# One uniform order of work for the iterations of a fused attention and expert kernel

**Profile.** How to read it: one execution, slowest core, us unless ns; L and a number is a source line. 1 busy time by engine, 2 the same in 40 slices (tenths; PEclk the granted TensorE clock), 3 DMA queues, 4 the chain that set the end, 5 groups by cost and what they waited for, 6 DMA issues and landing times.

```text
span 1854.2 us, 33274 instructions
## 1 busy us (share of the span) xinstructions
PE 1732.7 (93%) x8750; PEld 1448.1 (78%) x8750; DVE 1300.1 (70%) x4027; ACT 810.6 (44%) x1950; POOL 842.1 (45%) x1221
## 2 busy tenths in 40 slices
PE   8999989999999899989999999999998999888983
PEld 7888878887888788878887788778887777776772
DVE  5566468876887688868786788678867876653355
ACT  4444344434443445444553445444543443333444
POOL 6775355525553244333434333333333233665564
PEclk9999999999999999999999999999999999999997
DMA  9655455645555666676665666566666548444688
GB/s 326 232 213 196 171 185 189 192 151 199 177 186 168 214 205 205 199 241 217 211 199 194 197 231 209 185 192 228 209 217 225 176 169 315 147 141 142 246 308 328
DMA packets 195148, 386.41 MB, mean 208 GB/s; under 512 B 27328, under 2 KB 98144, under 8 KB 184480
## 3 DMA queue, kind: packets, MB, share of 16 engines
q1 hardware_dynamic: 176688, 344.53, 54.8%
q0 software_dynamic: 18288, 39.80, 6.9%
HBM read 261.64 MB, written 122.62 MB: 207 GB/s over the span
## 4 chain that ended last, share of the span: by engine, by line
PE 58%; DVE 17%; issue 11%; DMA 5%; ACT 4%; POOL 2%; SPq 1%; DVEq 1%; another core or an unknown queue 0%; ACTq 0%; POOLq 0%
PE psum L1607 16%; PE psum L1609 15%; PE psum L1608 15%; PE psum L1635 3%; ACT probs L1913 3%; PE psum L2496 2%; DVE probs L2057 2%; PE psum L2498 2%; PE psum L2497 2%; DVE pT_lo L2068 2%; DVE probs_blocks L2080 2%; DMA probs_strips<-probs_blocks 2%; DMA probs_moved<-probs_strips 1%; DVE route_product L700 1%; PE psum L376 1%
## 5 line engine op out<-in xcount | busy, mean ns | idle before, releaser
L1471 POOL TENSOR_SCALAR probs<-probs,row_inv 128x128 f32<-128x128 f32 (+3 forms) x512 | 292.5, 596 | 435.2 <-DVE row_inv L2065 434.3
L1913 ACT ACTIVATE probs<-probs,neg_max 128x512 f32<-128x512 f32 (+3 forms) x512 | 281.9, 553 | 296.0 <-DVE neg_max L2057 295.3
L1607 PE MATMUL psum<-xT_hi,w_hi 128*128 128x512 f32 x640 | 256.6, 401 | 16.4 <-DVE oT_lo L2068 16.0
L1609 PE MATMUL psum<-xT_hi,w_lo 128*128 128x512 f32 x640 | 250.7, 392 | 0.0
L1608 PE MATMUL psum<-xT_lo,w_hi 128*128 128x512 f32 x640 | 250.4, 391 | 0.0
L2057 DVE CUSTOM_DVE_ANT_0 probs<-psum,causal 128x512 f32<-128x512 f32 (+3 forms) x512 | 220.8, 485 | 27.2 <-issue 15.6
L1935 ACT ACTIVATE qT_hi<-psum 128x512 fp32r<-128x512 f32 x128 | 76.2, 596 | 284.6 <-PE psum L1609 282.0
L1607 PE MATMUL psum<-wo_hi,oT_hi 128*128 128x512 f32 x496 | 198.0, 399 | 2.1 <-DVE y_acc L2115 2.1
L1609 PE MATMUL psum<-wo_hi,oT_lo 128*128 128x512 f32 x496 | 194.7, 392 | 0.0
L1608 PE MATMUL psum<-wo_lo,oT_hi 128*128 128x512 f32 x496 | 194.4, 392 | 0.0
L1607 PE MATMUL psum<-kT_hi,qT_hi 128*128 128x512 f32 (+3 forms) x512 | 168.3, 329 | 17.3 <-DVE qT_lo L2101 17.3
(11 more groups left out here) (255 smaller groups left out, 4003.5 us busy)
## 6 DMA issues: line engine op xcount, KB each, us to landing
w_hi<-split_qk_weights SPq DMA_DIRECT2D x140, 256.0 KB, 5.8
w_lo<-split_qk_weights SPq DMA_DIRECT2D x140, 256.0 KB, 7.0
probs_strips<-probs_blocks SPq DMA_DIRECT2D x54, 640.0 KB
probs_moved<-probs_strips SPq DMA_DIRECT2D x216, 160.0 KB
wo_hi<-split_out_weights SPq DMA_DIRECT2D x27, 1024.0 KB
wo_lo<-split_out_weights SPq DMA_DIRECT2D x27, 1024.0 KB
expert_weights_hi_lo<-split_expert_weights SPq DMA_DIRECT2D x8, 2048.0 KB, 10.2
x_in<-in_L_attn_x_dram SPq DMA_DIRECT2D x8, 1024.0 KB, 6.1
```

Of the source, the lines that this page charges most:

```text
L1471: last = pool.tensor_scalar(p, p, row_inv[:, buf, i:i + 1], 1.0, ALU.mult, ALU.mult)
L1607: pe.matmul(dst, hi_s, hi_m, start=start, stop=False)
L1609: return pe.matmul(dst, lo_s, hi_m, start=False, stop=stop)
L1913: last = act.activation(probs[:, buf, a:a + w], probs[:, buf, a:a + w], ACT.Exp, bias=neg_max[:, buf, i:i + 1], scale=-1.0, accum_out=row_ ...
```

**Old kernel.**

- Time, median of 3 runs: 1856.01 us (1852.25 to 1860.41)
- The profiled execution: 1856.01 us, span 1854.2 us
- TensorE (PE) matmuls: 1732.7 us busy, 93% of the span
- VectorE (DVE): 1300.1 us, 70%
- ScalarE (ACT): 810.6 us, 44%
- GpSimd (POOL): 842.1 us, 45%
- Granted TensorE clock, mean: 0.986
- GpSimd subtraction at line 1489: 128 instructions, median 544 ns
- Chain that ended last: PE 58%, DVE 17%, issue 11%, DMA 5%, ACT 4%

**Reference program.**

```python
q, k, v = heads(x @ wq), heads(x @ wk), heads(x @ wv)      # 16, 4, 4 heads of 128
x = layernorm(x + causal_softmax(q @ k.T / sqrt(128)) @ v @ wo)
logits = clip(x @ gate_w.T, -50, 50)
top_w, top_idx = top_k(logits, 2)
rw = softmax(top_w)
deltas = softmax(expert_atom_weights) @ atoms
weighted = deltas * sigmoid(importance)
vals = einsum('tk,tks->ts', rw, weighted[top_idx])
out = x @ W.T + segment_sum((x[:, cols] * vals).T, rows).T
x = layernorm(x + out)
```

**Patch.** Seven things change, all within the attention part:

- GpSimd's `low_piece`: eight subtractions of 128x128 become one of 128x1024 through a strided view.
- TensorE, "first" moved iterations: the third value row goes behind the query of head 3, and the scores of head 3 go ahead of the fourth value row. ScalarE's copy of the third value row goes behind `moved_pT`.
- ScalarE and VectorE, "first" moved iterations: `qT(n + 2)` goes behind the exponentials and behind `turn_blocks`, as in the other moved iterations.
- VectorE: the route places of "first" and "group" iterations go from the start of the next iteration, behind its first maxima, to the end of their own, ahead of `add_rows`.
- VectorE: the route shares of those iterations go from ahead of `inverse(n + 4)` to behind it.
- VectorE, "batch" iterations with a route: dot products 3 and 4 go ahead of `inverse(n + 3)`, where number 2 is already, and number 5 goes right behind it; number 6 goes between the two low output halves. All four stood behind one or both of these halves.
- VectorE, the same iterations: the key's low half goes from behind dot product 5 to behind dot product 7.

```diff
--- before.py
+++ after.py
@@ -1484,10 +1484,8 @@
 
         def low_piece(b, g):
             wait_apart(pool, s_piece_hi, piece_number(b, g) + 1, s_passed)
-            raw = F.piece_raw[:].rearrange("p (r e) -> p e r", e=NE)
-            for e in range(NE):
-                last = pool.tensor_tensor(F.piece_lo[:, e], raw[:, e], F.piece_hi[:, e].bitcast(F32), ALU.subtract)
-            last.then_inc(s_piece_lo, 1)
+            pool.tensor_tensor(F.piece_lo[:], F.piece_raw[:].rearrange("p (r e) -> p e r", e=NE), F.piece_hi[:].bitcast(F32),
+                               ALU.subtract).then_inc(s_piece_lo, 1)
 
         def scatter(number):
 
@@ -1811,10 +1809,13 @@
             if kind == "end":
                 last_group(it, n, route)
                 return
-            if kind == "first":
+            if kind == "first" and not moved:
                 filler(2)
             pe.wait_ge(s_q_lo, n + 3)
             query(3, it, BANK_A)
+            if kind == "first" and moved:
+                filler(2)
+                scores(n + 3, 1)
             if kind == "batch" and not moved:
                 turn_x(b + 1, (0, 1), route)
             if kind == "batch" and moved:
@@ -1823,7 +1824,8 @@
                 filler(3)
             if kind == "batch" and not moved:
                 turn_x(b + 1, (2, 3), route)
-            scores(n + 3, 1)
+            if not (kind == "first" and moved):
+                scores(n + 3, 1)
             if kind == "batch" and moved:
                 turn_x(b + 1, (2, 3), route)
             key_first = is_key_first(kind, route)
@@ -1971,13 +1973,9 @@
         def iteration(b, g, it, kind, route, job):
             n = it * G
             moved = is_moved(kind, route)
-            if kind == "first" and moved:
+            exps(n + 1, 1)
+            if moved:
                 qT(n + 2, 0, BANK_A)
-                exps(n + 1, 1)
-            else:
-                exps(n + 1, 1)
-                if moved:
-                    qT(n + 2, 0, BANK_A)
             if kind == "first":
                 v(b, 0)
             if moved:
@@ -1992,13 +1990,14 @@
             pT(it, 1, kind, route)
             if not moved:
                 exps(n + 2, 0)
-            if kind == "first":
+            if kind == "first" and not moved:
                 v(b, 2)
             if kind != "end":
                 qT(n + 3, 1, BANK_A)
             if kind == "first":
                 if moved:
                     moved_pT(n, it, 0)
+                    v(b, 2)
                 v(b, 3)
             elif moved:
                 moved_pT(n, it, 0)
@@ -2148,15 +2147,9 @@
             key_first = is_key_first(kind, route)
             banks = banks_as(kind, route)
             maxima(n + 1, 1)
-            if early:
-                route_places(dve, R, tt - 1)
-            if kind == "first" and moved:
-                qT(n + 2, 0, BANK_A)
-                turn_blocks(n, it, 0)
-            elif moved:
+            if moved:
                 turn_blocks(n, it, 0)
                 qT(n + 2, 0, BANK_A)
-            if moved:
                 inverse(n + 1, 1)
             if not route and kind == "first":
                 split_entries(dve, N)
@@ -2234,16 +2227,16 @@
             if kind == "batch" and moved:
                 low_xT(dve, F, psum, b + 1, (2, 3), BANKS_PT[:2])
             if early and moved:
-                route_logits(dve, R, tt, (2,) if kind == "batch" else (3,), products)
+                route_logits(dve, R, tt, (2, 3) if kind == "batch" else (3,), products)
             if late and moved:
                 route_normalize(dve, R, tt)
                 route_logits(dve, R, tt, (0, 1, 2), products)
-            if route and kind != "batch":
+            if route:
                 route_logits(dve, R, tt, (4,) if early else (3,), products)
             for q in quads[1:2]:
                 equal_indices(dve, N, q)
             inverse(n + 3, 1)
-            if route and kind != "batch":
+            if route:
                 route_logits(dve, R, tt, (5,) if early else (4, 5), products)
             for q in quads[1:2]:
                 count_later(dve, N, upper, q)
@@ -2253,7 +2246,7 @@
             if kind == "end":
                 pT(n, 2, moved)
             if route:
-                route_logits(dve, R, tt, (3,) if kind == "batch" else (6,), products)
+                route_logits(dve, R, tt, (6,), products)
             for q in quads[2:3]:
                 equal_indices(dve, N, q)
             if kind == "end":
@@ -2261,14 +2254,11 @@
             oT(n, 0, 1, banks)
             if kind == "end":
                 pT(n, 3, moved)
-            if route and kind == "batch":
-                route_logits(dve, R, tt, (4, 5), products)
-                kT(it + 1)
             if route:
-                route_logits(dve, R, tt, (6, 7) if kind == "batch" else (7,), products)
+                route_logits(dve, R, tt, (7,), products)
             for q in quads[2:3]:
                 count_later(dve, N, upper, q)
-            if not key_first and kind != "end" and not route:
+            if not key_first and kind != "end":
                 kT(it + 1)
             if kind != "end" and not moved:
                 pT(n, 2, moved)
@@ -2296,8 +2286,6 @@
                 table_sums_high(dve, E, table)
             if job == "last" and g == 2:
                 table_experts(dve, E, table)
-            if moved and kind != "batch":
-                route_shares(dve, R, tt)
             if kind != "end":
                 inverse(n + 4, 0)
             else:
@@ -2318,7 +2306,9 @@
                 route_ranked(dve, R, tt, BANKS_PT[0])
 
             if moved and kind != "batch":
+                route_shares(dve, R, tt)
                 ranked()
+                route_places(dve, R, tt)
             if kind == "first" and route:
                 wait_apart(dve, s_seed, b + 1, s_passed)
             add_rows(it, 0, banks)
```

**After the run.** The edit cost 1.5% of the run time.

The changed kernel took 1884.32 us against 1857.84 us, a ratio of 1.0152 (95% interval 1.0121 to 1.0183): slower by 1.5%. The profiled execution's span grew from 1854.2 to 1878.6 us.

What follows compares the result with a forecast made beforehand. TensorE was taken to set the pace in the attention loops, so only its waits counted. Terms 20 + 6 - 9 = 17 us, cut to 13 us for slack, gave 1869 us, between 1850 and 1884 us.

Steps and rivals of the forecast that it cites:

- the discount for slack: Boundary term: slack may catch up part of a delay, so the summed 17 us was taken as 13 us.
- One subtraction instead of eight is hidden and worth nothing.: GpSimd's eight small subtractions become one: 1 or 2 us less GpSimd work in each of 16 iterations, hidden, worth nothing.
- TensorE waits for q's low half.: Attention loops: TensorE stands still only a few microseconds per batch, 2.7 us of them for q's low half.
- the places only change sides of the maxima: Ends of "first" and "group" iterations: VectorE's route places only swap sides with the maxima; no separate cost was given.
- The shares behind the reciprocal add 1.0 us at each of 20 boundaries, 20 us.: "First" and "group" ends: shares add about 1.4 us before maxima, transposes, q's low half; taken as 1.0 us each, +20 us.
- The order of the first iteration saves about 9 us.: "First" iteration: earlier query 3 and scores remove waits, -2.7 us, against +1.9 us for later q; together about -9 us.
- The price that it set against them: "First" iteration: q's low half follows block transposes (1.8 us) and late-starting exponentials, +1.9 us.
- The dot products ahead of the low output halves cost 6 us.: "Batch" iteration: three more 0.6 us dot products ahead of each low output half; +1 us in six batches, +6 us.

**Why the direction was right and the size too small.**

The kernel is slower because two parts of the change meet: the merged subtraction on GpSimd, one instruction of 3.05 us, now runs while VectorE does the small routing operations, which have moved to stand ahead of the addition that TensorE waits for. One of these operations, of 8 elements, takes 2.83 us there and ends with the subtraction, and TensorE waits for the addition twelve times, 2.7 to 2.9 us each. The changed kernel was 1.5% slower (1884.32 us against 1857.84 us). With the subtraction split into eight again the loss was 0.6% (1865.54 us), with the routing order put back and the subtraction still merged there was a gain of 1.0% (1838.20 us), and the merge alone, put into the kernel before, cost nothing (ratio 0.9987, 0.9972 to 1.0001).

The direction was forecast for the order's sake, and without the merge the rest of the change, in which the order costs most, does make the kernel 0.6% slower. That this time, 1865.54 us, lies near the forecast of 1869 us is luck in part: the gain of the first iterations was put too small by 6 to 8 us, and the discount for slack took 4 us off.

- **"One subtraction instead of eight is hidden and worth nothing."** This step failed. It was judged by GpSimd's own time, of which about 1 us was indeed saved in each of the 16 pieces (3.05 us instead of 3.96 us). What it does to VectorE was left out. In the changed kernel a product of 8 elements with two inputs in SBUF, one of the small routing operations, took 2.83 us and ended with the subtraction; the same product took at most 0.48 us with eight short subtractions, and 0.17 us when it ran ahead of the subtraction. With the new order the merge costs 18.8 us (17 us by the ratios); twelve waits that are 1.6 to 1.8 us longer make 20 us. "SBUF — State Buffer" of the Trainium skill says in "SBUF: two separate sides" that VectorE and GpSimd share a pair of ports which one instruction holds until it ends, and that VectorE needs it for an operation with two SBUF inputs or in a two-port mode. The rows agree for the two inputs, and the maxima, which read PSUM and one SBUF tile, kept their 0.68 us beside the same subtraction. An integer operation with one SBUF input was held up as well, for 1.20 us to the end of a merged subtraction; whether it ran in such a mode is not shown.
- **"TensorE waits for q's low half."** For the batches without a piece of the expert weights this was right: in batches 1 and 2 the waits for it at the boundaries (the ends of the first three iterations of a batch) grew from 0.25 to 0.29 us to 1.2 us each. In batches 3 to 6 another wait comes ahead of it, for the addition of the first output row: twelve times 2.7 to 2.9 us, 33.1 us together, where the kernel before had none. The forecast had no term for it, since it held that the places only change sides of the maxima. They now also stand ahead of this addition, 1.1 us of work, and so do the shares. With eight subtractions in the new order these waits were 1.1 us each. After eight of the twelve long waits TensorE's clock is granted at its lower level, 1.2 GHz, for a while, and TensorE was busy for 8.1 us more than with eight subtractions, where the clock stayed up. But this is not a further cost of that size: behind the four without a lower clock TensorE waited 1.2 us for q's low half instead, and an iteration took 46.4 to 46.7 us either way.
- **"The shares behind the reciprocal add 1.0 us at each of 20 boundaries, 20 us."** Right in size as long as the subtraction is in eight: there the new order of shares and places costs 19.5 us (22 us by the ratios; the boundaries are 21, three in each of batches 1 to 7). The way was only in part the one described, since in batches 3 to 6 13.3 us of it are waits for the output row. With the merged subtraction the same order costs 46.1 us. Cutting the raw sum of 17 us to 13 us for slack moved the forecast further off.
- **"The order of the first iteration saves about 9 us."** Right in kind, too small: alone it saved 17.4 us, or 15 us by the ratio (1836.33 us, ratio 0.9920, 0.9891 to 0.9950). The waits for the low halves of o and of the probabilities fell from 11.2 and 10.5 us to 3.4 and 3.0 us. The forecast had left out the second of these, of about 2.1 us in each "first" iteration. Its own terms do not give the 9 us either: 0.8 us in the six looped batches and 2.5 us in the last one make 7.3 us. The price that it set against them is there too: the waits for q's low half grew from 13.1 to 18.8 us.
- **"The dot products ahead of the low output halves cost 6 us."** About right. All but the routing order and the merge had a ratio of 0.9943, the first iterations alone 0.9920, a difference of 4 us with overlapping intervals; in the traces of these two kernels the six iterations concerned took 5.9 us longer together with the dot products moved.

In sum 17 us were forecast before the discount. By the ratios of the separate kernels, 22 us are for the order, 17 us for the merge in that order and 4 us for the dot products, and 15 us are saved, together the 28 us or 1.5% of the changed kernel (26.5 us by its medians). The sum has to come out, since each kernel differs from the next by one part, so it proves nothing by itself; what it shows is that the merge, put at nothing, is over half of the loss.

Two things stay open. In the old order the merge saved 7.9 us beside the new first iterations and 5.6 us alone (2 us by the ratio, whose interval holds nothing). One operation of the shares at the end of each of four "batch" iterations, which is held up to the end of the eighth subtraction or of the merged one, fell from 2.42 to 1.45 us there, but that this is the cause was not shown. And how much the overlap costs was not isolated by moving the subtraction. Placed at the end of the iteration it removed the waits for the output row (0.8 us in all), but SyncE, which stores the piece in order, then sent the block transposes of the next iteration 3.7 us after they were ready, and the kernel took 1916.01 us.

**What to carry to other kernels.**

A long instruction on GpSimd is not free because GpSimd has time: ask which operations of VectorE with two SBUF inputs fall into its span, and whether TensorE waits behind them. Small integer operations and casts with one SBUF input belong on the same list. Several short instructions are no safe way out: at the places of this change VectorE got in between them (0.48 us at most), at the end of a "batch" iteration it was held up for 2.42 us until the last of the eight. One long one is as good if the operations beside it read PSUM, or if nothing waits for them. Two reorderings that are each priced against the kernel before can meet, so put both on one timeline before adding them up, and when moving an operation, look also at who stores its result and what stands behind that store in the queue.

**What the hardware showed that was not expected.**

- An operation of 8 elements took 2.83 us instead of 0.17 us on VectorE, with no semaphore wait shown: the profile counts the time in which it is held up as busy. VectorE's busy time rose from 1300.1 to 1331.8 us with the same 4027 instructions.
- Eight short GpSimd subtractions in a row can hold up VectorE as one long one does: the kernel before has an operation of one element of 2.42 us, four times, and an integer operation with one SBUF input of 2.35 us beside them. In the kernel with the new order and eight subtractions, VectorE's products of 8 elements in the same stretch took at most 0.48 us.
- One GpSimd subtraction of 128x1024 took 3.05 us, eight of 128x128 together 3.96 us; the merge saves only 0.9 us.
- Waits of 2.7 to 2.9 us on TensorE were followed by the lower clock in eight of twelve cases (granted clock of the next 3 us 0.50 to 0.72); waits of 1.1 us at the same place were not. The iterations behind them were equally long with and without it, since a wait of 1.2 us took the place of the slower matmuls.
